# The first pair's rotations copied out of PSUM, the second pair's layer 0 split around layer 1 of the first, and loads straight from a doubled input

**Profiler page.** The page is one execution under the profiler, slowest core; times in us unless marked ns, Lnnn a source line. Parts: engine busy times, 40 slices in busy tenths (PEclk is TensorE's granted clock), DMA queues, the critical chain, the costliest instruction groups (busy, mean ns, idle before and its releaser), DMA issues.

```text
span 1020.2 us, 16373 instructions
## 1 busy us (share of the span) xinstructions
PE 1014.1 (99%) x4740; PEld 340.3 (33%) x4740; DVE 925.5 (91%) x520; ACT 738.8 (72%) x1244; POOL 890.8 (87%) x229
## 2 busy tenths in 40 slices
PE   9999999999999999999999999999999999999998
PEld 3333333333333333333333333333333333333332
DVE  6898998999989999899989989899898998999986
ACT  1776867777777768777687686786777767777772
POOL 6998979799797897978979799897989979899695
PEclk9999999999999999999999999999999999999999
DMA  9999395694947939389484985929769196792500
GB/s 269 266 246 242 95 232 133 150 215 107 233 110 176 223 95 234 84 200 216 102 190 106 218 198 125 235 52 224 174 152 243 41 226 149 174 211 68 121 0 9
DMA packets 70688, 166.94 MB, mean 164 GB/s; under 512 B 29280, under 2 KB 29536, under 8 KB 70624
## 3 DMA queue, kind: packets, MB, share of 16 engines
q1 hardware_dynamic: 68800, 162.13, 68.5%
q10 hardware_dynamic: 1824, 4.20, 1.4%
HBM read 164.69 MB, written 9.96 MB: 171 GB/s over the span
## 4 chain that ended last, share of the span: by engine, by line
PE 95%; DMA 3%; SPq 1%; POOL 0%; issue 0%; DVE 0%; ACT 0%; POOLq 0%
PE acc L764 68%; PE last_two L764 26%; DMA x0rot<-x_twice 2%; DMA x_twice<-xt 1%; PE acc L796 1%; SPq L253 1%; POOL zp L412 0%; SPq L275 0%; SPq L246 0%; DVE sums L457 0%; ACT act_sb L592 0%; DVE rows L463 0%; PE xk L796 0%; PE last_two L796 0%; POOLq L409 0%
## 5 line engine op out<-in xcount | busy, mean ns | idle before, releaser
L412 POOL TENSOR_TENSOR zp<-x0rot,half 128x2048 f32<-128x2048 f32 x192 | 871.6, 4576 | 113.3 <-ACT half L607 105.5
L493 DVE TENSOR_TENSOR zv<-x0rot,xk 128x2048 f32<-128x2048 f32 x316 | 709.8, 2280 | 72.7 <-ACT xk L607 58.2
L764 PE MATMUL acc<-zv,w_sb 128*64 128x512 f32 x2160 | 562.7, 592 | 0.1
L764 PE MATMUL acc<-zp,w_sb 128*64 128x512 f32 x1152 | 354.0, 593 | 0.0
L607 ACT COPY half<-act_sb 32x512 f32<-32x512 f32 x504 | 310.6, 616 | 9.3 <-POOL zp L412 2.2
L764 PEld LDWEIGHTS acc<-zv,w_sb 128*64 128x64 f32 x2160 | 180.7, 137 | 362.5 <-issue 346.1
L607 ACT COPY xk<-act_sb 32x512 f32<-32x512 f32 x504 | 292.6, 581 | 6.4
L764 PE MATMUL last_two<-zv,w_sb 128*64 128x512 f32 x880 | 224.6, 592 | 0.2 <-POOL zp L412 0.2
L493 DVE TENSOR_TENSOR zv<-x0rot,last_two 128x2048 f32<-128x2048 f32 x64 | 146.0, 2281 | 0.0
L764 PEld LDWEIGHTS acc<-zp,w_sb 128*64 128x64 f32 x1152 | 107.5, 137 | 110.5 <-issue 107.9
L592 ACT ACTIVATE act_sb<-acc 128x512 f32<-128x512 f32 x58 | 34.7, 598 | 133.0 <-PE acc L764 105.4
(11 more groups left out here) (39 smaller groups left out, 104.7 us busy)
## 6 DMA issues: line engine op xcount, KB each, us to landing
x0rot<-x_twice SPq DMA_DIRECT2D x374, 256.0 KB, 8.0
x0rot<-x_twice SPq DMA_DIRECT2D x250, 128.0 KB, 8.4
x0rep<-xt SPq DMA_DIRECT2D x124, 128.0 KB, 2.7
x_twice<-xt SPq DMA_DIRECT2D x64, 128.0 KB, 10.5
xj<-xt SPq DMA_DIRECT2D x60, 64.0 KB, 3.6
x0rot<-x_twice ACTq DMA_DIRECT2D x10, 256.0 KB, 12.5
out<-rows SPq DMA_DIRECT2D x124, 12.0 KB, 7.3
w_sb<-w SPq DMA_DIRECT2D x2, 512.0 KB, 15.9
```

The costliest lines, as they stand in the source:

```text
L412: i = nc.gpsimd.tensor_tensor(zp[:, z % NZP].rearrange("p a c -> p (a c)").rearrange("p (a c) -> p a c", a=na), x0rot[:, slot, a0:a0 + na, ...
L493: i = nc.vector.tensor_tensor(zv[:, z % NZV].rearrange("p a c -> p (a c)").rearrange("p (a c) -> p a c", a=na), x0rot[:, slot, a:a + na, c ...
L764: last = [nc.tensor.matmul(out[K * blk:K * blk + K, :], lhsT, rhs[blk], start=first, stop=end) for blk in range(2)]
```

**Timings so far.**

| what | value |
|---|---|
| time, median of 3 runs | 1022.71 us (1021.55 to 1022.94) |
| the profiled execution's own time, and its span | 1021.97 us, 1020.2 us |
| granted TensorE clock, share of full speed | 0.999 |
| busy: TensorE, VectorE, GpSimd, ScalarE | 99%, 91%, 87%, 72% |
| one VectorE multiply of a chunk (128x2048); one of a single rotation (128x1024) | 2.28 us; 1.22 us |
| GpSimd multiply of a chunk (128x2048) | 4.58 us |
| TensorE, one chunk of two rotations, first weight load to the next chunk's (25.09 to 26.80) | 1.71 us |
| first matmul of layer 1 of pair 0 | at 23.78 us |
| first weight load of layer 1 of pair 1 | at 37.10 us |

**Computes.**

```python
B, M, D = (2048, 32, 16)          # LAYERS = [64, 64, 64]
x0 = embeddings
xk = x0
outs = []
for W in (W0, W1, W2):            # (32, 32, 64), (32, 64, 64), (32, 64, 64)
    xk = jax.nn.relu(jnp.einsum('bmd,bhd,mhk->bkd', x0, xk, W))
    outs.append(jnp.sum(xk, axis=2))
return jnp.concatenate(outs, axis=1)
```

**Patch.** The input is laid down twice in HBM by the host's layout step, so `x0_twice` and the transfers that made it are gone, in every pair. In the first period, layer 0 takes four rotations instead of five, and the sixteen-field rest goes by the `joint` product, as in later periods; `joint` runs in period 0 for pairs 0 and 1, and its weights are padded on the host. Pair 0's four turned rotations are copied by ScalarE from PSUM to `x0rot` (`keep_turn`), by blocks that alternate with VectorE's reads, and aren't loaded. Pair 1's rotations come by DMA, and TensorE turns nothing for it. Of pair 1's layer 0, rotations 0 and 1 are multiplied before layer 1 of pair 0, and rotations 2 and 3 within it, after its second VectorE chunk (TensorE: after the first GpSimd chunk, `"late"`). GpSimd adds up the weights of layer 0, which VectorE did. The first loads are reordered over the queues of SyncE and ScalarE, and the weights of layer 1 are loaded in two halves.

```diff
-A0 = 5
+A0 = 4
...
+PE_ORDER_FIRST = [("v", 0), ("v", 1), ("g", 0), ("late", 0), ("v", 2), ("g", 1), ("v", 3), ("both", 4)]
...
-TURNS = [4, 5]
-TURN_BUF = [[0, 1, 2, 0], [1, 2, 0, 1, 0]]
-
-PICK = [(0, 1), (2, 3), (4,)]
+TURN_BUF = [0, 1, 2, 0]
+TURNS = len(TURN_BUF)
+
+PICK = [(0, 1), (2, 3)]
...
+def vec_number(w, k, c):
+
+    if w.tc == 0 and k == 2:
+        return 2 + 3 * c
+    if w.tc == 0 and k == 3:
+        return 3 + c if c < 2 else 4 + c
+    return vec_ord(w.tc, k) + c
 
...
-                window = twice[Q * a0 + q:Q * a0 + q + M, bass.ds(p * PAIRW, PAIRW)]
+                window = xt[Q * a0 + q:Q * a0 + q + M, bass.ds(p * PAIRW, PAIRW)]
...
             load_rep(sp, 0, 0, range(2))
-            make_twice(0)
+            load_joint(0)
             load_rep(sp, 1, 1, range(2))
-            wait_twice(0)
-            for g in (2, 0):
-                load_group(sp, 0, 0, g, range(2))
-            make_twice(1)
-            sp.dma_start(w_sb[1][:], w1).then_inc(w12_landed[1], 16)
-            for g in (1, 3, 4):
-                load_group(sp, 0, 0, g, range(2))
-            wait_twice(1)
-            for g in range(len(LOADS)):
-                load_group(sp, 1, 1, g, range(2) if g < 3 else range(Q))
-            make_twice(2)
+
+            for a, landed in enumerate((first_landed, x_landed[1][0])):
+                for q in range(Q):
+                    sp.dma_start(x0rot[M * q:M * q + M, 1, a, :],
+                                 xt[Q * a + q:Q * a + q + M, bass.ds(PAIRW, PAIRW)]).then_inc(landed, 16)
+            sp.dma_start(w_sb[1][:, 0:4], w1[:, 0:4]).then_inc(w12_landed[1], 16)
+            for g in (2, 3):
+                load_group(sp, 0, 0, g)
+            load_group(sp, 1, 1, 1)
+            load_group(sp, 0, 0, 4, range(2))
+            for g in (2, 3, 4):
+                load_group(sp, 1, 1, g)
             sp.dma_start(w_sb[2][:], w2).then_inc(w12_landed[2], 16)
-            make_twice(3)
-            sp.wait_ge(wj_zeroed, 1)
-            for j in range(4):
-                for blk in range(2):
-                    at = 32 * j + 16 * blk
-                    sp.dma_start(wj_sb[at:at + 16, :, K * blk:K * blk + K], w0j).then_inc(wj_landed, 16)
+            sp.wait_ge(zj_ready, 1)
...
+            pool.wait_ge(w0_landed, 16 * 3)
+            nc.gpsimd.tensor_tensor(w0_sb[:], w0_sb[:], w0t_sb[:], ALU.add).then_inc(w0_summed, 1)
...
-            nc.gpsimd.tensor_tensor(zv[:, 2, 0, :], x0rot[:, 0, A0 - 1, :], x0rep[:, 0, :], ALU.mult).then_inc(unit4_made, 1)
+            pool.wait_ge(spread_made, 5)
+            pool.wait_ge(wj_landed, 16)
+            nc.gpsimd.tensor_tensor(wj_sb[0:64, 0, :], wj_sb[0:64, 0, :], wj_sb[0:64, 1, :], ALU.add).then_inc(wj_summed, 1)
+            pool.wait_ge(wj_summed, 1)
+            pool.wait_ge(xj_landed, 64)
+            nc.gpsimd.tensor_tensor(zj[0:64], xj[0:64, 0, :], xj[0:64, 1, :], ALU.mult).then_inc(zj_ready, 1)
+            pool.wait_ge(zj_ready, 1)
...
+                        if w.tc == 0 and k == 3 and c < 2:
+                            pool.wait_ge(turns_kept, 2 * (a0 + na))
+                        if w.tc == 0 and k == 4 and c == 0:
+                            pool.wait_ge(first_landed, 64)
...
+                            dve.wait_ge(turns_kept, 2 * (a + na))
+                    number = vec_number(w, k, c)
...
+                    if c == 1 and w.tc == 0 and k == 3:
+                        first_unit(1, 2)
+                        first_unit(1, 3)
                     if c == 0:
-                        if k >= 2 and not (w.tc == 0 and k == 3):
-                            sum_over_d(w, k - 2)
+                        if k >= 2:
+                            sum_over_d(w, 0 if w.tc == 0 and k == 3 else k - 2)
...
             def first_unit(p, a):
-                z = 3 * p + a // 2
-                dve.wait_ge(rep_landed[p], 16 * Q)
-                dve.wait_ge(turned, sum(TURNS[:p]) + a + 1)
-                x = turn_buf[TURN_BUF[p][a]][:, :]
-                if a % 2 == 0 and z >= NZV:
-                    dve.wait_ge(zv_used, z + 1 - NZV)
-                i = nc.vector.tensor_tensor(zv[:, z % NZV, a % 2, :], x, x0rep[:, p, :], ALU.mult)
-                i.then_inc(half_made if a % 2 == 0 and a < A0 - 1 else zv_ready, 1)
+                z = vec_number(When(0), 2 * p, a // 2)
+                out = zv[:, z % NZV, a % 2, :]
+                if p == 0:
+                    dve.wait_ge(rep_landed[0], 16 * Q)
+                    dve.wait_ge(turned, a + 1)
+                    x = turn_buf[TURN_BUF[a]]
+                    nc.vector.tensor_tensor(out[:, 0:BLK], x[:, 0:BLK], x0rep[:, 0, 0:BLK], ALU.mult).then_inc(block0_read, 1)
+                    if a < TURNS - 1:
+                        dve.wait_ge(turns_kept, 2 * a + 1)
+                    i = nc.vector.tensor_tensor(out[:, BLK:PAIRW], x[:, BLK:PAIRW], x0rep[:, 0, BLK:PAIRW], ALU.mult)
+                else:
+                    dve.wait_ge(p1_x0_ready, 1)
+                    dve.wait_ge(first_landed if a == 0 else x_landed[1][a // 2], 64)
+                    if a % 2 == 0 and z >= NZV:
+                        dve.wait_ge(zv_used, z + 1 - NZV)
+                    i = nc.vector.tensor_tensor(out, x0rot[:, 1, a, :], last_two[:, :], ALU.mult)
+                i.then_inc(half_made if a % 2 == 0 else zv_ready, 1)
 
             def first_period():
-                w = When(0)
-                first_unit(0, 0)
-                dve.wait_ge(w0_landed, 64)
-                nc.vector.tensor_tensor(w0_sb[:], w0_sb[:], w0t_sb[:], ALU.add).then_inc(w0_summed, 1)
-                first_unit(0, 1)
-                first_unit(0, 2)
-                first_unit(0, 3)
-                first_unit(1, 0)
-                first_unit(1, 1)
-                sum_over_d(w, 0)
-                for a in range(2, A0):
-                    first_unit(1, a)
+                for p, a in ((0, 0), (0, 1), (0, 2), (0, 3), (1, 0), (1, 1)):
+                    first_unit(p, a)
                 for k in (3, 4, 5):
-                    stage(w, k)
+                    stage(When(0), k)
...
+
+                act.wait_ge(turned, a + 1)
+                if a == TURNS - 1:
+                    unit_made(act, 0, a)
+                for blk in (1, 0):
+                    if blk == 0:
+                        act.wait_ge(block0_read, a + 1)
+                    nc.scalar.copy(x0rot[:, 0, a, BLK * blk:BLK * blk + BLK],
+                                   turn_buf[TURN_BUF[a]][:, BLK * blk:BLK * blk + BLK]).then_inc(turns_kept, 1)
+
             def first_period():
 
-                act.wait_ge(zv_ready, FIRST_CHUNKS0 - 1)
-                act.wait_ge(unit4_made, 1)
-                act.sem_inc(zv_ready, 1)
+                w = When(0)
+                for a in range(TURNS - 1):
+                    keep_turn(a)
+                act.wait_ge(rep_landed[1], 16 * Q)
+                act.wait_ge(turns_kept, 2 * 3)
+                unit_made(act, 0, 2)
+                for blk in range(2):
+                    last = nc.scalar.copy(last_two[:, BLK * blk:BLK * blk + BLK], x0rep[:, 1, BLK * blk:BLK * blk + BLK])
+                last.then_inc(p1_x0_ready, 1)
+                keep_turn(TURNS - 1)
+                load_group(act, 0, 0, 4, range(2, Q))
                 act.sem_inc(xk0_ready[0], 1)
-                relu(When(0), 0)
-                act.wait_ge(xk1_ready, 1)
+                act.wait_ge(p1_x0_ready, 1)
+                act.sem_inc(xk0_ready[0], 1)
+                relu(w, 0)
+                act.dma_start(w_sb[1][:, 4:A], w1[:, 4:A]).then_inc(w12_landed[1], 16)
+                act.wait_ge(spread_done, 1)
                 for blk in range(2):
-                    last = nc.scalar.copy(half1[:, 0, BLK * blk:BLK * blk + BLK], last_two[:, BLK * blk:BLK * blk + BLK])
+                    last = nc.scalar.copy(half1[:, 0, BLK * blk:BLK * blk + BLK], xk0[0][:, BLK * blk:BLK * blk + BLK])
                 last.then_inc(half1_ready, 1)
-                act.wait_ge(twice_made[1], 32)
-                for g in range(3):
-                    load_group(act, 1, 1, g, range(2, Q))
-                act.wait_ge(zv_ready, 2 * FIRST_CHUNKS0)
-                act.sem_inc(xk0_ready[0], 1)
-                rest(When(0))
+                unit_made(act, 1, 3)
+                fill_xk1(w, 3)
+                rest(w)
...
 
             load_rep(act, 0, 0, range(2, Q))
-            act.wait_ge(w0_zeroed, 2)
-            act.dma_start(w0_sb[:, 0:4, :], w0[:, 0:4, :]).then_inc(w0_landed, 16)
-            act.dma_start(w0_sb[0:32, 4, :], w0[0:32, 4, :]).then_inc(w0_landed, 16)
+            act.dma_start(w0_sb[:], w0[:, 0:A0, :]).then_inc(w0_landed, 16)
             act.dma_start(w0t_sb[32:128, 0, :], w0t[32:128, 0, :]).then_inc(w0_landed, 16)
-            act.dma_start(w0t_sb[:, 1:4, :], w0t[:, 1:4, :]).then_inc(w0_landed, 16)
+            act.dma_start(w0t_sb[:, 1:A0, :], w0t[:, 1:A0, :]).then_inc(w0_landed, 16)
```

(167 more changed lines are left out.)

31 lines of the change are left out of this document (9 added, 22 removed).

**Predicted.** TensorE's dense stream from layer 1 on was taken as the bound, so its start decides: late half's end 27.7 plus 12.9 gives 40.6 instead of 37.10, 3.5 us slower, late weights perhaps 1 to 3 more; forecast 1026.3 us, range 1023.3 to 1030.0.

**After the run.** Run time went up by 1.1%.

| kernel | time, median (lowest to highest) | ratio to the kernel before, 95% interval |
|---|---|---|
| before, in the same comparison | 1022.33 us (1021.55 to 1022.94) | |
| changed | 1033.58 us (1033.45 to 1034.07) | 1.0109 (1.0097 to 1.0120) |

The change costs 11.2 us. The profiled execution took 1033.65 us, with a span of 1031.8. All of the loss lies ahead of layer 2 of pair 0: its first matmul is already 11.7 us later (51.64 before, 63.35 after), and TensorE's last matmul is as much later (1015.47 before, 1027.15 after). From the one to the other TensorE needs 963.8 us in both kernels, so dropping the transfers of the later pairs neither costs nor gains anything.

A forecast was written before the change was run, and what follows sets the result against it.

The forecast's parts named there:

- the path that it named: First pair's layer 1 starts sooner; the late half ends at about 27.7, second pair's layer 1 starts at about 40.6.
- the wait for the layer-1 weights: Second part of the layer-1 weights, queued behind two loads, could land late and add 1 to 3 us.
- the sum: Late half's end at about 27.7 plus 12.9 us: second pair's layer 1 at about 40.6 instead of 37.10, 3.5 us slower.
- The way to the other side: Second pair's operands come in time, only the late half's 1.72 is added: ends 2.5 us earlier, 1020.2; faster given 0.1.

**Why the prediction was wrong.**

The prediction was 1026.3 us with a range up to 1030.0, slower at 0.75; the kernel took 1033.58, against 1022.33 before. The direction was right, and so was the path that it named (layer 1 of the first pair sooner, the late half of the second pair's layer 0 and all behind it later). The size was not: the wait for the layer-1 weights was taken at 1 to 3 us, outside the sum, and was 6.6.

**The main cause.** Two loads that TensorE needs within the first pair's layer 1 land late. The second half of the layer-1 weights, issued behind ScalarE's ReLU at 14.76, landed at 26.05, while the first product had been ready since 18.95: TensorE stood idle for 7.65 us. With this load issued near 4.6 us instead, the kernel took 1030.66 us. Hidden behind it were the loads of the second pair's rotations 2 and 3, whose multiply, the "late half", began only at 27.54; with these put ahead of the first pair's rotations 4 and 5 as well, it took 1024.43. So some 9 of the 11.2 us come from the order of the loads. With the rotations put ahead and the weights left late it took 1033.42, that is, nothing was gained: the two waits overlap, and the weights' is the one that counts.

**The step that failed.** The prediction forecast the first layer-1 matmul at 19.5, and put the late weights at 1 to 3 us, outside its sum. They moved that matmul to 26.10, by 6.6; the late half ended on TensorE at 35.2 instead of the forecast 27.7, and the kernel took 7.3 us more than forecast. The prediction named as the cause the two loads of 256 KB ahead of the weights in ScalarE's queue. What it did not reckon with is that these loads, issued from 12.43 on, moved nothing until 18.0: the DMA engines were full (share 1.04) with SyncE's loads until then. Only from 18.0 on did the two queues share, 282 packets each up to 24.5. Had ScalarE's queue begun 1.0 us after the issue, as its first load did (issued at 0.76, moving from 1.8 on), the weights would have landed near 21.5, 2 us after 19.5 and within the 1 to 3 us (an estimate from these times). Why the queue began so late is open.

**A term that was missing.** TensorE's clock. The sum counted idle time as idle time only. After the idle stretches of 7.65 and 4.24 us the matmuls ran at the lower level (1.2 GHz) for a while: sixteen matmuls took 5.66 us instead of 3.43, eight took 3.15 instead of 1.72. That is some 3.7 us which no wait shows. The Trainium skill has this on its page "TensorE: Matmul & The Clock Gate", in the section "What's actually happening": the throttled state is the default, and activity releases it. The trace agrees: the granted clock is 0.81 in the idle window from 20 to 26 us, 0.62 in the one after it, where matmuls follow one another, and 1.00 from 32 to 44.

**A load that was overlooked.** The prediction took the operands of the late half as there when VectorE comes to them. With the weights early, VectorE stood idle for 5.43 us ahead of this multiply, until 27.20; with the rotations put ahead it began at 21.25 without a wait. In the changed kernel this is hidden behind the weights.

**What held.** From the second pair's ReLU to its first layer-1 matmul the prediction reckoned 12.9 us, unchanged; after the change it is 12.8 (35.41 to 48.18). The ReLU came 11.68 us later than before (35.41 instead of 23.73), and TensorE's last matmul by the same 11.68: the delay of the late half reached the end of the kernel undiminished. The first pair's ReLU was forecast at 14.4 and came at 14.74. With both loads early, the late half ended at 27.3 (27.7 forecast) and the second pair's layer 1 started at 40.71 (40.6 forecast): the prediction's sum without weights fits the kernel that has these two loads in time. In part that is luck. The forecast had TensorE idle for some 4 us just ahead of the second pair's layer 1; in this kernel it waited 2.94 us earlier, for the loads that were put behind, ran sixteen slow matmuls, and came to the second pair at 40.71 without a break, when its product had been ready since 40.19. This kernel was 1.8 us slower than before by the medians (1024.43 against 1022.66), and 2.8 between the two profiled executions (1024.78 and 1021.97), where the sum said 3.5.

**The transfers that were dropped.** The prediction counted the doubling copies as nothing, since TensorE hardly waits for transfers later on. For the later part that held: from the first matmul of layer 2 of pair 0 to the last one TensorE needs 963.8 us before and after. At the start it did not quite hold. Taken alone out of the kernel before, their removal made it 1023.79, ratio 1.0012 (1.0002 to 1.0022), 1.1 us slower: the sum of the layer-0 weights and GpSimd's product of the fifth rotation waited longer for their loads and came 0.9 and 2.3 us later (at 9.25 and 13.76 instead of 8.38 and 11.51). Likely the loads that had waited for the copies, and now start at once, crowd them; that isn't tested.

**The way to the other side** that the prediction named, a stage without a break from 19.5 and a time of 1020.2, did not come about in any run. Whether the place of the late half, behind two VectorE chunks and one of GpSimd, costs anything by itself stays open. Put one place sooner, behind the first VectorE chunk, with both loads early, the kernel took 1025.20: the late half's multiply could begin only at 23.39, as its operands were not there sooner, and TensorE idled for 3.77 us ahead of it.

**What to carry to other kernels.**

Before a start-up phase is reordered to begin the dense work sooner, write down for each load when it is wanted, when it can be issued, and how many bytes are in flight ahead of it on all queues. Here the DMA engines were full from 10 us on, and bringing the compute forward moved the wait onto the loads: a load of 256 KB took 11.3 us to land. Don't take it that a load on an idle queue begins at once while the other queue fills the engines; here it took 5.6 us. A weight load issued from a compute engine's program, behind an operation of that engine, has its issue time set by that operation (here 14.76 us): put it before, where the order of the loads allows. And when TensorE idles in a start-up phase, count the idle time and the slow matmuls that follow it.

**What the runs showed of the hardware.**

- Loads newly issued on one queue began late beside a full other one. ScalarE's queue of the changed kernel had moved nothing since 10 us; its loads issued from 12.43 on moved no byte until 18.0, while SyncE's queue moved 534 packets. In the four other runs of the changed start, with loads or the late half moved, the same loads began to move some 5.5 us after their issue. At the start of the kernel, with the engines idle, it was 1.0 us (0.76 to 1.8). What sets the 5.6 us is not shown.
- Once both queues had work, they moved the same number of packets: 282 and 282 in the changed kernel from 18.0 to 24.5 us, 515 and 514 in the kernel before from 14.8 to 26.0. The Trainium skill, page "DMA: Bandwidth & Descriptors", section "Queues, rings and completion order", says that each DMA engine takes turns between the queues it has work for, packet by packet. The trace agrees.
- Fewer transfers made the start slower. Without the doubling copies the kernel before lost some 1.1 us, and the sum of the layer-0 weights and the first GpSimd product began 0.9 and 2.3 us later than with them.
- A matmul train that returned after 3.77 us of idleness paid for it: the late half moved one place forward took 3.47 us for eight matmuls instead of 1.72, at a granted clock of 0.50.
- The fall can come after the matmuls are back. With both loads early TensorE idled for 2.94 us; the granted clock was 1.00 in that gap, and 0.74 and 0.61 in the 2.36 and 2.82 us that followed, in which sixteen matmuls took 5.18 us instead of 3.43.
